# Moving side pieces of a bidirectional LSTM encoder from ScalarE to VectorE, with the fp16 input rows laid out anew

## The diff under test

58 pieces (some 64, most 128 columns wide) leave ScalarE's `beside`; in their place VectorE's `beside` gets 44 pieces of 128 columns. On ScalarE remain six, the squares. Pieces that VectorE did as two of 64 columns become one of 128, and the copies that made the third block of rows ("ones") go. VectorE's pieces number 97 instead of 87. Before, XK held the rows high, low and XC the rows high, ones; now XK holds high, high and XC low, ones. The weights follow: WK holds high, low and WC high, bias, and WC's high half is copied from WK by a DMA. A few TensorE pieces move to other half steps.

```diff
+            sp.wait_ge(S["wk"], 2)
+            sp.dma_start(WC[UP, :], WK[UP, :]).then_inc(s_wc, 16)
...
-        WEIGHT_PIECES = 24
-        HIGH_AT, LOW_AT = 84, 90
+        WEIGHT_PIECES = 12
+        HIGH_AT, LOW_AT = 85, 97
...
-                elif hs in (55, 56, 58, 59):
-                    k = (55, 56, 58, 59).index(hs)
+                elif hs in range(58, 62):
+                    k = 61 - hs
...
-                elif hs in range(61, 65):
-                    text_raw(1, hs - 61)
-                elif hs in range(73, 77):
-                    text_raw(0, hs - 73)
+                elif hs in range(62, 66):
+                    text_raw(1, hs - 62)
+                elif hs in range(77, 81):
+                    text_raw(0, hs - 77)
...
             pe.wait_ge(S["wc"], 2)
+            pe.wait_ge(s_wc, 16)
...
@@ ScalarE, beside @@
-                if hs in range(4, 8):
-                    sums_part(AHEAD, hs - 4)
-                elif hs in range(9, 13):
-                    last_probs(hs - 9)
-                elif hs in range(16, 20):
-                    k = hs - 16
...
-                elif hs in (33, 34, 35, 37):
-                    last_sums((33, 34, 35, 37).index(hs))
-                elif hs in range(42, 46):
-                    sums_part(STRIPS - 1, hs - 42)
-                elif hs in range(61, 65):
-                    m = hs - 61
...
-                elif hs in range(HIGH_AT, HIGH_AT + WEIGHT_PIECES):
-                    decoder_high(hs - HIGH_AT)
...
@@ VectorE @@
-                return v.tensor_tensor(XK[DOWN, c], xs[DOWN, c], XK[DOWN, c], ALU.subtract)
+            def image_low(q, c):
+                v.wait_ge(S["xk_img"], q)
+                v.wait_ge(S["memset"], 8)
+                return v.tensor_tensor(XC[UP, c], xs[UP, c], XK[UP, c], ALU.subtract)
...
+            def sums_part(n, k):
...
+                ins = v.tensor_copy(ysb[half * D:half * D + D, :].rearrange("c (q e n) -> c e q n", q=4, e=2)[:, e, :, :],
+                                    p_x1[e * D:e * D + D, :].rearrange("c (n m) -> c m n", m=16)[:, m:m + 4, :])
...
+            def decoder_high(n):
...
+                v.tensor_scalar(high, src, scale, None, ALU.mult).then_inc(S["ud_hi"], 1)
...
-                    lows(WC[UP, :], A("Wx2", D), WK[UP, :], 2, W_SCALE, S["wc"])
+                    lows(WK[DOWN, :], A("Wx2")[DOWN, :], WK[DOWN, :], 2, W_SCALE, S["wc"])
...
-            image_ones(1, 0)
-            text_low(TXT_CHUNKS - 1, 0, CC, p_t)
-            text_ones(TXT_CHUNKS - 1)
+            text_low(TXT_CHUNKS - 1, p_t)
             image_low(1, slice(0, CC)).then_inc(S["x_img"], 1)
 
-            SCALED_AT = (43, 44, 45, 46, 47, 48, 49, 52)
+            SCALED_AT = (41, 46, 47, 48, 49, 52, 53, 54)
+            COPIED_AT = (67, 68, 73, 74)
+            TEXT_AT = (62, 63, 64, 65, 66, 75, 76, 77)
...
-                if hs in range(0, 9):
-                    text_piece(TXT_CHUNKS - 2 - hs // 3, hs % 3, p_t)
-                elif hs == 9:
+                if hs in range(0, 3):
+                    text_low(TXT_CHUNKS - 2 - hs, p_t)
+                elif hs == 3:
+                    image_low(1, slice(CC, 2 * CC)).then_inc(S["x_img"], 1)
+                elif hs in range(4, 8):
+                    sums_part(AHEAD, hs - 4)
+                elif hs == 8:
                     recips(STRIPS - 1)
-                elif hs in range(10, 14):
-                    k = hs - 10
+                elif hs in range(9, 13):
+                    last_probs(hs - 9)
+                elif hs in range(13, 17):
...
+                elif hs in range(33, 37):
+                    last_sums(hs - 33)
+                elif hs in range(42, 46):
+                    sums_part(STRIPS - 1, hs - 42)
...
-                elif hs in range(76, 88):
-                    text_piece(3 - (hs - 76) // 3, (hs - 76) % 3, p_x1)
+                elif hs in TEXT_AT:
...
+                elif hs in COPIED_AT:
+                    text_copy(1, COPIED_AT.index(hs))
+                elif hs in range(81, 85):
+                    text_copy(0, hs - 81)
+                elif hs in range(HIGH_AT, HIGH_AT + WEIGHT_PIECES):
+                    decoder_high(hs - HIGH_AT)
```

More of the change, by code:

```diff
@@ L213, in build @@
         p_x = [p_x0, p_x1]
-        s_ca, s_cu, s_ce, s_cd, s_cl, s_cb, s_cc, s_bias, s_mask, s_ids = [sem("s_" + n) for n in (
-            "ca", "cu", "ce", "cd", "cl", "cb", "cc", "bias", "mask", "ids")]
+        s_ca, s_cu, s_ce, s_cd, s_cl, s_cb, s_cc, s_bias, s_mask, s_ids, s_wc = [sem("s_" + n) for n in (
+            "ca", "cu", "ce", "cd", "cl", "cb", "cc", "bias", "mask", "ids", "wct")]
         s_xg = [sem(f"s_xg{i}") for i in range(BUFS)]
@@ L262, in decoder_weights @@
         def decoder_weights(n):
-            net, g, half = n // 8, n % 8 // 2, n % 2
-            c = slice(g * 128 + half * 64, g * 128 + half * 64 + 64)
+            net, g = n // 4, n % 4
+            c = slice(g * 128, g * 128 + 128)
             src = A(("Ud", "Wd0", "Wd1")[net])[:, c]
@@ L268, in decoder_weights @@
             high, low = (Ua, Ul) if net == 0 else (Wda, Wdl)
-            return src, high[:, at:at + 64], low[:, at:at + 64], (2.0 if g == 0 else 1.0) * U_SCALE
-        WEIGHT_PIECES = 24
-        HIGH_AT, LOW_AT = 84, 90
+            return src, high[:, at:at + 128], low[:, at:at + 128], (2.0 if g == 0 else 1.0) * U_SCALE
+        WEIGHT_PIECES = 12
+        HIGH_AT, LOW_AT = 85, 97
         tc = [p_x0[:, B * (1 + d):B * (2 + d)] for d in range(2)]
@@ L723, in beside @@
                     late_attn_out(STRIPS - 1, hs - 45, p_b)
-                elif hs in (55, 56, 58, 59):
-                    k = (55, 56, 58, 59).index(hs)
-                    if k == 0:
+                elif hs in range(58, 62):
+                    k = 61 - hs
+                    if k == 3:
                         pe.wait_ge(S["txtn"], 2)
@@ L730, in beside @@
                     ins = text_normal(k, p_x1)
-                    if k == 3:
+                    if k == 0:
                         ins.then_inc(S["tn_mm"], 1)
-                elif hs in range(61, 65):
-                    text_raw(1, hs - 61)
-                elif hs in range(73, 77):
-                    text_raw(0, hs - 73)
+                elif hs in range(62, 66):
+                    text_raw(1, hs - 62)
+                elif hs in range(77, 81):
+                    text_raw(0, hs - 77)
                 for c in LATE:
@@ L1023, in image_high @@
                 act.copy(XK[:, c0 * CC:c1 * CC], xs[:, c0 * CC:c1 * CC]).then_inc(S["xk_img"], 1)
[L1025 to L1037, removed]
             def last_exps(j):
@@ L1048, in last_exps @@
                     ins.then_inc(S["exp"], 1)
[L1050 to L1073, removed]
             act.wait_ge(s_ca, 16)
@@ L1108, in _ @@
             last_exps(3)
+            SQUARED_AT = (18, 19, 21, 22)
             def beside(hs):
-                if hs in range(4, 8):
-                    sums_part(AHEAD, hs - 4)
-                elif hs in range(9, 13):
-                    last_probs(hs - 9)
-                elif hs in range(16, 20):
-                    k = hs - 16
+                if hs in SQUARED_AT:
+                    k = SQUARED_AT.index(hs)
                     if k == 0:
@@ L1154, in beside @@
                         act.activation(sqT[:, c * CC:c * CC + CC], p_t[0:D, 0:CC], ACT.Square).then_inc(S["sq"], 1)
[L1155 to L1165, removed]
             def step(d, t, par, zp):
@@ L1348, in normalised, with image_cast @@
                 return v.scalar_tensor_tensor(xs[:, c], o, X_SCALE, spread[:, c], ALU.mult, ALU.mult)
-            def image_ones(q, ch):
-                c = slice(ch * CC, ch * CC + CC)
+            def image_cast(q, c):
                 v.wait_ge(S["xs"], q)
+                v.tensor_copy(XK[:, c], xs[:, c]).then_inc(S["xk_img"], 1)
+            def image_low(q, c):
+                v.wait_ge(S["xk_img"], q)
                 v.wait_ge(S["memset"], 8)
-                v.tensor_copy(XC[UP, c], xs[UP, c])
@@ L1356, in image_low @@
-            def image_low(q, c):
-                if c.start % CC == 0:
-                    v.wait_ge(S["xk_img"], q)
-                return v.tensor_tensor(XK[DOWN, c], xs[DOWN, c], XK[DOWN, c], ALU.subtract)
-            def text_low(k, h0, h1, o):
-                at, m = (IMG_CHUNKS + k) * CC, k % 4 * CC
[L1364 to L1367, removed]
@@ L1369, in text_ones, with text_high @@
-            def text_ones(k):
-                c = slice((IMG_CHUNKS + k) * CC, (IMG_CHUNKS + k) * CC + CC)
-                v.wait_ge(S["memset"], 8)
[L1372 to L1378, removed]
+                return v.tensor_tensor(XC[UP, c], xs[UP, c], XK[UP, c], ALU.subtract)
+            def text_high(k, o):
+                at, m = (IMG_CHUNKS + k) * CC, k % 4 * CC
+                if k == 3:
+                    v.wait_ge(S["tn_mm"], 2)
```

(117 more changed lines are left out.)

## The computation

```python
# h: 64 image tokens from a patch attention, then 128 hashed text tokens; B=8, T=192, D=64, hidden 128
x = layernorm(h)
h_fwd = lstm(x @ Wf + bf, Uf)                      # 192 steps, one after the other
h_bwd = lstm(x @ Wb + bb, Ub, reverse=True)        # 192 steps
latent = concat([h_fwd, h_bwd], axis=-1)           # last states
dec = lstm(broadcast(latent) @ Wd + bd, Ud)        # 192 steps more
h = h + dec @ Wo + bo
h = h + top_half_tokens_ffn(layernorm(h))          # the other tokens pass
# one LSTM step: z = x_t @ W + b + h @ U; i, f, o = sigmoid; g = tanh
#                c = f * c + i * g; h = o * tanh(c)
```

## Where the time went without the edit

| what | value |
|---|---|
| median of 3 runs | 723.7 us |
| the profiled execution: its time, its span | 724.05 us, 722.2 us |
| VectorE busy in the span | 510.5 us (71%) |
| TensorE busy (matmul) | 554.3 us (77%) |
| ScalarE busy | 316.3 us (44%) |
| mean granted TensorE clock | 0.545 of full speed (0.50 from 70 us on) |
| half steps: first cell tanh (L1175) | starts at 64.3 us |

### One profiled run, no edit

How to read it: one execution, slowest core, us unless ns; L and a number is a source line. 1 busy time by engine, 2 the same in 40 slices (tenths; PEclk the granted TensorE clock), 3 DMA queues, 4 the chain that set the end, 5 groups by cost and what they waited for, 6 DMA issues and landing times.

```text
span 722.2 us, 29105 instructions
## 1 busy us (share of the span) xinstructions
PE 554.3 (77%) x10362; PEld 458.4 (63%) x10362; DVE 510.5 (71%) x3824; ACT 316.3 (44%) x2000; POOL 80.5 (11%) x275
## 2 busy tenths in 40 slices
PE   7997999888878888888876576776776776677774
PEld 5765878666777777777765455555565555555553
DVE  4787888898777777777776565665665565666577
ACT  2686555555555555555553233333333333333330
POOL 7684021000000000000000010011011011001100
PEclk9998555555555555555555555555555555555555
DMA  8990000000000000000000000000000000000001
GB/s 334 394 382 4 4 3 3 4 3 4 4 1 0 0 0 0 0 0 0 0 2 2 2 1 1 0 0 0 0 0 0 0 0 0 0 0 0 1 1 23
DMA packets 5764, 21.20 MB, mean 29 GB/s; under 512 B 2625, under 2 KB 2755, under 8 KB 3654
## 3 DMA queue, kind: packets, MB, share of 16 engines
q1 hardware_dynamic: 4134, 19.65, 6.9%
q0 software_dynamic: 768, 0.53, 0.3%
q10 hardware_dynamic: 800, 0.20, 0.1%
HBM read 19.99 MB, written 0.39 MB: 28 GB/s over the span
## 4 chain that ended last, share of the span: by engine, by line
DVE 36%; PE 30%; ACT 18%; issue 9%; POOL 5%; DMA 1%; DVEq 0%; ACTq 0%; POOLq 0%
PE zA L508 15%; ACT p_x L1175 11%; DVE prod L1503 9%; DVE G L1509 8%; DVE ha L1522 8%; ACT G L1169 6%; DVE H L1523 4%; PE p_a L508 4%; DVE hb L1528 4%; PE zB L508 2%; PE p_b L508 2%; PE p_x L508 2%; POOL emb L397 2%; PE p_t L508 2%; PE p_small L508 1%
## 5 line engine op out<-in xcount | busy, mean ns | idle before, releaser
L1175 ACT ACTIVATE p_x<-G 128x8 f32<-128x8 f32 x576 | 103.8, 180 | 217.9 <-DVE G L1509 217.9
L508 PE MATMUL zA<-ha,Ua 128*128 128x8 f16 x1149 | 113.3, 175 | 71.5 <-DVE ha L1522 68.9
L1503 DVE SCALAR_TENSOR_TENSOR prod<-G 128x16 f32<-128x16 f32 x576 | 101.0, 175 | 81.0 <-ACT G L1169 77.7
L1522 DVE TENSOR_TENSOR ha<-osc,p_x 128x8 f16<-128x8 f32 x576 | 93.6, 162 | 86.3 <-ACT p_x L1175 82.7
L508 PEld LDWEIGHTS zA<-ha,Ua 128*128 128x128 f16 x1149 | 81.5, 104 | 113.9 <-DVE ha L1522 105.6
L1169 ACT ACTIVATE G<-zA 128x24 f32<-128x24 f32 x384 | 73.0, 190 | 127.8 <-PE zA L508 125.9
L508 PE MATMUL zA<-ha,Ul 128*128 128x8 f16 x1149 | 105.3, 168 | 0.0
L1509 DVE SCALAR_TENSOR_TENSOR G<-prod 128x8 f32<-128x8 f32 x576 | 95.8, 166 | 6.6
L1515 DVE TENSOR_SCALAR osc<-G 128x8 f32<-128x8 f32 x576 | 94.2, 164 | 0.0
L508 PE MATMUL zA<-hb,Ua 128*128 128x8 f16 x1149 | 92.0, 174 | 0.5 <-DVE hb L1528 0.2
L508 PEld LDWEIGHTS zA<-ha,Ul 128*128 128x128 f16 x1149 | 85.4, 108 | 0.1
(11 more groups left out here) (296 smaller groups left out, 1585.6 us busy)
## 6 DMA issues: line engine op xcount, KB each, us to landing
X<-xg SPq DMA_DIRECT2D x8, 1024.0 KB, 9.7
XT<-xt SPq DMA_DIRECT2D x8, 1024.0 KB, 13.7
ca<-packa SPq DMA_DIRECT2D x2, 512.0 KB, 13.9
ca<-packa SPq DMA_DIRECT2D x1, 768.0 KB, 13.4
ca<-packa SPq DMA_DIRECT2D x1, 264.5 KB, 3.4
emb<-table,hidx POOLq DMA_INDIRECT x16
ca<-packa SPq DMA_DIRECT2D x1, 221.5 KB, 13.7
out<-fin SPq DMA_DIRECT2D x2, 96.0 KB, 1.9
```

The source lines that it names most:

```text
L508: return pe.matmul(o, l, r, start=start, stop=stop, skip_group_check=True)
L1175: act.activation(tc[d], G[d][:, 1 - par, 0, :], ACT.Tanh, scale=0.5).then_inc(L["tanhc"][d], 1)
L1503: v.scalar_tensor_tensor(prod[d][:, :, :], G[d][:, par, 2:4, :], 1.0, G[d][:, par, 0:2, :], ALU.add, ALU.mult).then_inc(L["prod"][d], 1)
L1522: v.tensor_tensor(ha[d][:, :], osc[d][:, :], tc[d], ALU.mult).then_inc(L["ha"][d], 1)
```

## Expected

The prediction took the half-step loop over TensorE, ScalarE and VectorE to bound the first 108 half steps. Savings of 2.1 us against 1.9 us added came to about nothing, so it forecast 723.5 us, range 719.0 to 727.5 us.

## Measured

Run time went down by 0.88%.

The changed kernel takes 717.59 us (median of 4 runs, 716.94 to 718.65) against 724.27 us for the kernel before (4 runs, 722.59 to 725.03; three of them are the runs given ahead of the prediction). The ratio is 0.9912, with a 95% interval of 0.989 to 0.9935: faster by 0.9%, where a change of about nothing was forecast.

A forecast was written before the change was run, and what follows sets the result against it.

The forecast's parts named there:

- The loop of 0.81 us without a piece: First 108 half steps: one half step, running over TensorE, ScalarE and VectorE in turn, takes 0.81 us without a side piece.
- ScalarE's pieces cost 0 to 0.08 us extra: Half steps with side pieces: some 30 pieces cost 0 to 0.08 us extra on ScalarE, against 0.12 us on VectorE.
- A 128-column piece on VectorE gives 0.64 + 0.29 = 0.93 us: Half step with such a piece: VectorE's six recurrent instructions need 0.64 us, the piece adds 0.29 us, giving 0.93 us.
- The sum "-2.1 + 1.9": Whole kernel: 2.1 us saved against 1.9 us added by pieces moved to VectorE, about nothing in all.
- The run-up, 0.2 us: Before the first half step: a shorter run-up saves about 0.2 us.
- The way to the other side: Gain beyond noise, about 720 us, if ScalarE pieces delayed the gates more often; faster by over 0.3% had chance 0.32.

## Review

### Why the prediction was wrong

**The cause.** The kernel became faster because the pieces left their place in ScalarE's order, between the cell tanh and the gates' tanh of the next half step. There each one delayed the gates, on which VectorE's product, the cell and so the next half step wait. With 40 of the pieces put back there, the first 128 half steps grew from 109.54 to 113.64 us; with the same 40 on ScalarE but behind the gates, where it waits for the cell, they took 108.72 us. That the pieces went to VectorE is not the point: the kernel before, with nothing changed but this place, fell to 719.28 us, against 723.92 us for its unchanged runs beside it.

The prediction went wrong at two steps of its sum: what a piece on ScalarE had cost was put too low, and what it would cost on VectorE was put too high.

**The loop of 0.81 us without a piece** was right: in the changed kernel 97 of the first 128 half steps take 0.80 to 0.83 us.

**ScalarE's pieces cost 0 to 0.08 us extra.** This step failed: the cost was put too low. The prediction took it from two half steps. It read the one of 0.89 us as a ScalarE piece alone and put the 1.12 us of the other down to a second piece on VectorE. But the trace of before has the same VectorE piece in both:

```profile
103.04 0.22 DVE L1359 TENSOR_TENSOR XK<-xs,XK 64x64 f16<-64x64 f32 x1
...
103.94 0.22 DVE L1359 TENSOR_TENSOR XK<-xs,XK 64x64 f16<-64x64 f32 x1
```

So that piece cannot be what parts 0.89 from 1.12 us. With the pieces back on ScalarE and no piece on VectorE beside them, the half steps with a strided copy of the attention's sums that touches rows 64 to 127 took 1.12 us all the same, while one with such a copy on rows 0 to 63 took 0.89: the former began 0.21 us after the start of the cell tanh in front of it, the latter 0.11 us after it, and the gates' tanh behind it came 0.49 us after the cell tanh instead of 0.27. Most of the other pieces there made half steps of 0.87 to 1.06 us, 0.06 to 0.25 us over the loop; 19 of the 24 decoder weights of before cost 0.06 us each, as their half steps fell from about 0.87 to 0.81 us when ScalarE's pieces were only put later.

**A 128-column piece on VectorE gives 0.64 + 0.29 = 0.93 us.** This step failed too. It took the 0.87 us of a half step with a 64-column piece as VectorE's own work plus the piece, and added the wider piece in full. But the half step that it was read from had a low part (the low fp16 half of an input row) on rows 64 to 127, which runs alone: it began 0.20 us after `osc`, the instruction in front of it, while a copy on rows 0 to 63 began 0.08 us after it. A piece on rows 0 to 63 or on all rows overlaps its neighbours and fits in VectorE's wait for the cell tanh. In the changed kernel twelve 128-column low parts of the decoder weights, 0.285 us each, run in half steps of 0.80 to 0.82 us. One of them, between `osc` and `ha` (the new state):

```profile
147.46 0.17 DVE L1492 TENSOR_SCALAR osc<-G 128x8 f32<-128x8 f32 x1
147.53 0.28 DVE L1351 SCALAR_TENSOR_TENSOR Ul<-ca,Ua 128x128 f16<-128x128 f32 x1
147.79 0.16 DVE L1499 TENSOR_TENSOR ha<-osc,p_x 128x8 f16<-128x8 f32 x1
```

It begins 0.07 us after `osc` began, and `ha` follows 0.33 us after `osc`, as in a half step without it (0.32 to 0.33 us). The trace of before held the warning: the last six low parts of the decoder weights there, 64 columns on all rows, with nothing on ScalarE beside them, had half steps of 0.81 to 0.82 us:

```profile
163.02 0.22 DVE L1383 SCALAR_TENSOR_TENSOR Wdl<-ca,Wda 128x64 f16<-128x64 f32 x1
163.06 0.18 ACT L1175 ACTIVATE p_x<-G 128x8 f32<-128x8 f32 x1 [0.38 <-DVE G L1509]
...
163.28 0.16 DVE L1522 TENSOR_TENSOR ha<-osc,p_x 128x8 f16<-128x8 f32 x1
...
163.88 0.18 ACT L1175 ACTIVATE p_x<-G 128x8 f32<-128x8 f32 x1 [0.38 <-DVE G L1509]
```

The 0.93 us is about right only for the pieces that touch rows 64 to 127: when the low parts were moved back to those rows the half steps took 0.95 to 0.97 us, and the three strided copies of the first group that touch these rows, which the change did put on VectorE, take 0.94 to 0.97 us in it.

**The sum "-2.1 + 1.9"** thus had both terms wrong. Its second term was also small for its own prices: 30 pieces at 0.12 us, less 0 to 0.08 us each, are 1.2 to 3.6 us, not 1 to 2. What was measured, in the first 128 half steps: about 4.4 us gained by the place (the kernel before with its ScalarE pieces later, 114.42 to 110.04 us; 0.13 us of it from the squares, which the change left where they were); about 1.3 us by VectorE's new layout, the wider pieces and what else the change moved (110.04 to 108.72 us, with the pieces later on ScalarE in both); and about 0.8 us lost when the 40 pieces then went to VectorE and the squares back to their old place (108.72 to 109.54 us). Of this 0.8, 0.24 us lies in the half steps with the squares and about 0.6 in five strided copies that touch rows 64 to 127; the other pieces cost next to nothing on VectorE. That adds up to 4.9 us, the difference of the half steps. The first row by itself, with the low parts on rows 0 to 63 and not on 64 to 127, is worth 1.56 us in the changed kernel. How the 1.3 us are split between the layout, the wider pieces and the pieces that moved was not tested.

**The run-up, 0.2 us**, cannot be told from scatter: two profiles of the unchanged kernel before begin the loop at 64.32 and at 62.48 us. In the second the loop begins at nearly the same time as in the changed kernel (62.58 us), and beside it the account closes: 722.74 less 716.94 us is 5.8 us, of which 4.95 lie in the first 128 half steps and 0.86 behind the encoder. The rest of the 6.7 us between the medians is not accounted for; a later start in some executions would fit, but no trace shows it. What lies behind the encoder took 333.0 to 333.5 us in the three profiles of kernels with the old layout and 332.5 to 332.8 in the five with the new, so it comes with the change and not with the place in ScalarE's order. One early decoder step is 0.29 us of it (1.91 us before, 1.62 after, and within 0.01 us of that in all of these profiles); its cause stays open.

**The way to the other side** was named: the ScalarE pieces might have delayed the gates more often than the few rows showed, about 720 us. That is what happened, and with pieces on VectorE that cost little it went further, to 717.59 us.

### What to carry to other kernels

An engine that is 44% busy can still set the beat: ask what stands directly behind a side piece in that engine's own order, and whether the loop waits for it; putting the pieces behind that instruction, into the engine's own wait, gave here as much (716.76 us, 0.9911 of the kernel before) as moving them to another engine (717.59 us, 0.9912). Before adding a piece's duration to a loop, look whether it begins before its forerunner ends: here a 128-column piece that overlapped its neighbours and fitted a wait cost nothing. When two engines carry side pieces in the same half step, cost each from a half step in which it is alone.

### What the runs showed of the hardware

With its low part on rows 64 to 127, a 128-column piece on VectorE began 0.19 us after its forerunner did, instead of 0.07 us on rows 0 to 63, and its follower came 0.52 us after that forerunner instead of 0.33: the half step grew by 0.11 to 0.22 us, mostly 0.14, for the same work on other rows. ScalarE shows the same pattern: a copy from rows 0 to 63 to rows 0 to 63 began 0.11 us after the start of the cell tanh, one that writes rows 64 to 127 0.21 us after it, and the half step took 1.12 us instead of 0.89. The start of the loop scattered by 1.8 us between two executions of the same program.
